# Head loops written out, and a head's four output transposes put into four blocks of keys

## The diff under test

The loops over heads on all five engines become plain Python loops, so that every head has its own instructions and every wait a constant. The four transposes of the output of head g - 1 move from block 1 of head g to blocks 2, 12, 13 and 14, one each (the last head keeps them in block 1), and VectorE divides at the end of the head instead of ahead of its first maximum. Each transpose now counts on the semaphore, and the first weighing of a head waits for an earlier division.

```diff
+TURNS_AT = (2, 12, 13, 14)
...
-            with pool.Fori(1, HEADS // 2) as i:
-                for buf in range(2):
-                    pool.wait_ge(s_pv, i * (2 * KB) + (buf - 1) * KB)
-                    load_v(i * 2 + buf, buf)
+            for g in range(2, HEADS):
+                pool.wait_ge(s_pv, (g - 1) * KB)
+                load_v(g, g % 2)
...
-            exps(0, 0, True)
-            with act.Fori(0, (HEADS - 2) // 6) as i:
-                for n in range(1, 7):
-                    exps(i * 6 + n, n, False)
-            exps(HEADS - 1, 1, False, True)
+            for g in range(HEADS):
+                exps(g, g, g == 0, g == HEADS - 1)
...
-                dve.wait_ge(s_otr, g + 1)
+                dve.wait_ge(s_otr, (g + 1) * CB)
...
                 for pair in range(PAIRS):
-                    if pair == 0 and not first:
-                        divide(g - 1, m - 1)
                     max_groups(g + 1, m + 1, pair)
                 shift_rows(g + 1, m + 1, 4)
+                if not first:
+                    divide(g - 1, m - 1)
...
                 if kb == 0:
                     pe.wait_ge(s_vhead, g + 1)
+                    after(pe, s_out, g - 1)
...
-            def turn_out(g, m):
+            def turn_out(g, m, some=range(CB)):
 
                 pe.wait_ge(s_oT, g + 1)
-                for j in range(CB):
-                    last = nc.tensor.transpose(ps[:, 6 + m % 2, j * P:(j + 1) * P],
-                                               oT[:, m % 2, j * P:(j + 1) * P], ident_sb[:, :])
-                last.then_inc(s_otr, 1)
+                for j in some:
+                    nc.tensor.transpose(ps[:, 6 + m % 2, j * P:(j + 1) * P],
+                                        oT[:, m % 2, j * P:(j + 1) * P], ident_sb[:, :]).then_inc(s_otr, 1)
...
-                    if kb == 1 and not first:
+                    if kb == 1 and last:
                         turn_out(g - 1, m - 1)
+                    if kb in TURNS_AT and not first and not last:
+                        turn_out(g - 1, m - 1, (TURNS_AT.index(kb),))
```

More of the change, by code:

```diff
@@ L294, in _ @@
             set_shift(1, 1)
[L295 to L299, removed]
-                refill(g, g // H, g % 3)
[L301 to L307, removed]
+            for g in range(3, HEADS):
+                refill(g, g // H, g % 3)
                 set_shift(g - 1, (g - 1) % 3)
@@ L942, in head @@
                 for pair in range(PAIRS):
-                    if pair == 0 and not first:
-                        divide(g - 1, m - 1)
                     max_groups(g + 1, m + 1, pair)
                 shift_rows(g + 1, m + 1, 4)
[L948 to L952, removed]
+                if not first:
+                    divide(g - 1, m - 1)
+            for g in range(HEADS - 1):
+                if g == 1:
+                    dve.wait_ge(s_memset, 11)
+                head(g, g, g == 0, loads_of(g + 1))
             def turned(c):
@@ L1334, in _ @@
             scores(0, 0, 0, 0)
[L1335 to L1342, removed]
+            for g in range(HEADS):
+                if g == 1:
+                    pe.wait_ge(s_memset, 11)
+                head(g, g, g == 0, g == HEADS - 1, loads_of(g + 1))
+            weigh(HEADS - 1, HEADS - 1, KB - 1)
+            turn_out(HEADS - 1, HEADS - 1)
             def turn_tokens(c):
```

## What the kernel has to compute

```python
# x: (2, 2048, 256); 16 heads of 16 dimensions
v = log_map(mu, layernorm(x))
q, k = proj_h(v @ Wq.T), proj_h(v @ Wk.T)        # dimension 0 from the norm of the others
vv = (v @ Wv.T) in heads
sc = (-q0 * k0 + einsum('bhqc,bhkc->bhqk', q[..., 1:], k[..., 1:])) / dh ** 0.5
out = einsum('bhqk,bhkc->bhqc', softmax(sc), vv)
x = x + layernorm(project(exp_map(mu, out @ Wo.T)))
x = x + layernorm(ffn(layernorm(x)))             # token shift, sigmoid gate, squared relu
```

## Where the time went without the edit

| | before |
|---|---|
| median of 3 runs | 1377.98 us (1375.85 to 1379.37) |
| profiled execution, its own time | 1376.5 us |
| its span | 1374.6 us |
| TensorE busy | 1201.3 us, 87% |
| ScalarE busy | 1140.9 us, 83% |
| VectorE busy | 650.7 us, 47% |
| exponentials (L566) | 1024, mean 1025 ns |
| weighing matmuls (L1276) | 4096, mean 612 ns |
| code fetched (instruction queues q8, q14) | 1.21 MB and 0.39 MB |

### Profiler output for the unedited kernel

One profiled execution on the slowest core, in us unless ns is written; L12 is line 12 of the kernel. 1 busy time (PEld: TensorE's weight loads), 2 busy tenths in 40 slices (PEclk: granted clock), 3 DMA queues, 4 the chain that ended last, 5 costly groups with the idle time before them and its releaser, 6 DMA issues.

```text
span 1374.6 us, 23398 instructions
## 1 busy us (share of the span) xinstructions
PE 1201.3 (87%) x7776; PEld 369.7 (27%) x7776; DVE 650.7 (47%) x1148; ACT 1140.9 (83%) x1390; POOL 124.9 (9%) x138
## 2 busy tenths in 40 slices
PE   0998889999979999979999799999799999877795
PEld 0443312222212222212222122222122222445563
DVE  6663433344424444333334244444344333598988
ACT  3573499999979999979999799999799999557472
POOL 2333310000000000000000000000000001130113
PEclk9999999999999999999999899999999999988997
DMA  5223201100000000000110000000000000000003
GB/s 178 53 70 106 62 25 31 34 30 24 24 25 24 24 24 24 24 25 24 34 32 29 25 23 25 24 24 24 25 24 24 24 24 1 1 1 1 0 16 107
DMA packets 33217, 45.21 MB, mean 33 GB/s; under 512 B 6727, under 2 KB 25031, under 8 KB 33095
## 3 DMA queue, kind: packets, MB, share of 16 engines
q1 hardware_dynamic: 33095, 43.61, 10.7%
HBM read 30.87 MB, written 12.58 MB: 32 GB/s over the span
## 4 chain that ended last, share of the span: by engine, by line
PE 52%; ACT 20%; DVE 12%; issue 11%; ACTq 1%; SPq 1%; POOL 1%; DMA 1%; DVEq 0%; POOLq 0%
PE ps L1276 21%; PE ps L1265 18%; ACT work L566 18%; PE ps L1200 4%; PE ps L1166 3%; PE ps L1159 3%; DVE stats L685 3%; DVE work L1052 1%; PE ps L1284 1%; DVE v_sb L1013 1%; DVE y_sb L1013 1%; DVE y_sb L729 1%; DVE v_sb L914 1%; PE ps L1152 1%; ACTq L565 1%
## 5 line engine op out<-in xcount | busy, mean ns | idle before, releaser
L566 ACT ACTIVATE work<-ps 128x1024 f32<-128x1024 f32 x1024 | 962.6, 1025 | 72.4 <-PE ps L1265 45.6
L1276 PE MATMUL ps<-work,v_head 128*32 128x512 f32 x4096 | 552.3, 612 | 0.1
L821 DVE TENSOR_REDUCE group_max<-ps 128x2 f32<-128x1024 f32 x248 | 304.1, 1226 | 199.0 <-PE ps L1200 199.0
L1265 PE MATMUL ps<-q_two,k_two 64*128 64x512 f16 x1408 | 271.0, 392 | 67.2 <-ACT work L566 46.6
L1265 PEld LDWEIGHTS ps<-q_two,k_two 64*128 64x128 f16 x1408 | 65.3, 93 | 442.6 <-ACT work L566 401.7
L922 DVE COPY square<-ps 128x512 f32<-128x512 f32 x32 | 22.1, 691 | 271.2 <-PE ps L1276 271.2
L1265 PE MATMUL ps<-parts 64*128 64x512 f16 x640 | 122.2, 386 | 14.9 <-ACT work L566 13.0
L1276 PEld LDWEIGHTS ps<-work,v_head 128*32 128x32 f32 x4096 | 80.9, 108 | 128.5 <-issue 124.1
L345 POOL TENSOR_TENSOR v_head<-v_sb,one_col 128x256 f32<-128x256 f32 x32 | 19.6, 614 | 934.9 <-PE ps L1276 934.9
L1265 PEld LDWEIGHTS ps<-parts 64*128 64x128 f16 x640 | 29.8, 92 | 185.9 <-ACT work L566 176.3
L1200 PE MATMUL ps<-group_sums,q_two 63*128 63x512 f16 x352 | 70.7, 379 | 7.6 <-DMA q_two<-q_parts 5.8
(11 more groups left out here) (148 smaller groups left out, 919.0 us busy)
## 6 DMA issues: line engine op xcount, KB each, us to landing
k_two<-k_parts SPq DMA_DIRECT2D x44, 128.0 KB
x_sb<-in_x SPq DMA_DIRECT2D x8, 512.0 KB, 8.7
out<-y_sb SPq DMA_DIRECT2D x8, 512.0 KB, 2.9
q_parts<-parts SPq DMA_DIRECT2D x16, 240.0 KB, 2.5
k_parts<-parts SPq DMA_DIRECT2D x16, 240.0 KB, 2.4
k_two<-k_parts SPq DMA_DIRECT2D x44, 64.0 KB
q_two<-q_parts SPq DMA_DIRECT2D x44, 64.0 KB
k_two<-k_parts SPq DMA_DIRECT2D x44, 60.0 KB
```

The costliest lines, as they stand in the source:

```text
L566: nc.scalar.activation(probs[:, (m * KB + kb) % RING, half * 2 * CT:(half + 1) * 2 * CT].rearrange("p (a q) -> p a q", a=2), ps[:, half * ...
L821: nc.vector.tensor_reduce(group_max[:, m % 2, j:j + CB + 1:CB], ps[:, 4:6, :], AX_X, ALU.max).then_inc(s_gmax, 1)
L1265: last = nc.tensor.matmul(ps[:, half * 2 + n, :], kT[m % 3][rows, kb * P:(kb + 1) * P], qT[m % 3][rows, half * CT:(half + 1) * CT], start= ...
L1276: last = nc.tensor.matmul(ps[c * VW:(c + 1) * VW, 6 + m % 2, :], v_head[:, m % 2, kb, :], probs[:, (m * KB + kb) % RING, c * CT:(c + 1) * ...
```

## Forecast, written ahead of the run

ScalarE's exponentials were taken to set the pace of the head stage. From 1378 us, 32 us for the stops and 4 us for the transposes came off, giving 1342 us, range 1334 to 1354 us.

## On the chip

New time over old: 0.9754, so faster.

The changed kernel takes 1343.39 us (median of 4 runs, 1342.72 to 1344.29) against 1377.08 us of the kernel before on the same chip: a ratio of 0.9754, 95% interval 0.9737 to 0.9771. That is 33.7 us less.

What follows compares the result with a forecast made beforehand.

Steps and rivals of the forecast that it cites:

- the stops: ScalarE at the loop's four jumps back: 4 x 7.7 = 31 us, with about 1 us of slow heads after them 32 us.
- the stop is code being fetched: ScalarE's unexplained idle time, four times, 25.7 us in all, read as code fetched after a jump; written-out code runs straight on.
- strongest way to the other side: Longer written-out code meets fetch stalls at more places: ten of 7.7 us would give 1423 us; chance of slower 0.03.
- The 4 us: Output transposes put apart in the head stage: 0.13 us less per head, 4 us over 30 heads.
- 0.91 us: Cost to a head of the maxima transpose and the four output transposes together, as delays of ScalarE.
- 0.78 us: Cost to a head with output transposes apart: blocks 2, 11 and 13 pay 3 x 0.26 us.
- the two delays of 0.26 and 0.65 us: ScalarE delayed in each head: 0.26 us by the single maxima transpose, 0.65 us by four output transposes together.
- a distance of 0.93 us between exponentials: ScalarE in the head stage: next exponential starts 0.93 us after the last, so 32 need 29.8 us.
- share the delay: Of neighbouring blocks 11 to 14 every second transpose should be free, a late exponential giving TensorE slack in the next block.

## Looking back

### Why the prediction was right, and where it was not

The main cause: the loops of six heads had four jumps back, and at each ScalarE, which sets the pace of the heads, stood 6.2 to 6.6 us until its code was there again. Written out, the kernel fell from 1377.1 to 1343.4 us; with ScalarE's loop alone put back it took 1376.2 us.

The prediction gave 32 us to the stops. It read them from four long heads, 38.4 us beside 30.7 us, and from ScalarE's idle time there, put down to nothing that the profile could name. That held: all 29 distances between heads are now 30.73 us, and their sum fell by 33.0 us. Loops written out with the transposes left together took 1347.1 us, 30.0 us less than before, which is the stops minus a loss that was not foreseen (below); with that loss removed as well, 1343.1 us, the loops alone account for the whole gain. That the stop is code being fetched was a guess. It is borne out by ScalarE's loop with one head per pass, which took 1343.2 us with 29 jumps: 0.17 MB came on the instruction queue that carries ScalarE's code among others, against 0.43 MB with six heads per pass. With six heads per pass two packets of code came on that queue inside each stop; with one head per pass none came in a stretch of 178 us with six jumps. The Trainium skill, "Runtime: NRT & Kernel Launch", section "Instruction fetch mechanics", says that a taken branch to code outside the small window that an engine holds has to wait for that code to come by DMA. These runs agree: the long body (578 instructions executed per pass) stops for about 6 us, the short one (98) not at all.

The prediction's strongest way to the other side, fetch stalls of the longer straight code, did not occur: ScalarE has no "issue" wait ahead of its exponentials any more, and less code was fetched than before, 1.29 against 1.60 MB on both queues.

The 4 us that the prediction gave to putting the four output transposes into separate blocks came out in size (3.7 us, 1347.1 to 1343.4 us), but not for the reason given. The reason was that together with the transpose of the maxima they cost a head 0.91 us and apart only 0.78 us. With the loops kept, the spread alone gave 1375.9 us, a ratio of 0.9993 [0.9984, 1.0003], and heads of 30.72 in place of 30.74 us: nothing. The step that failed is the 0.91 us, the two delays of 0.26 and 0.65 us. They were reckoned against a distance of 0.93 us between exponentials, taken inside an undisturbed row. But an undisturbed block takes 1.87 us, so 16 of them take 29.9 us, not 29.8; of 30.74 us only 0.8 us are left for the transposes. Apart they also cost 0.8 us (30.73 - 29.9), about as forecast: neighbouring blocks do share the delay, 0.53 us for four of them although the transposes hold TensorE for 0.21 + 3 x 0.26 = 0.99 us. Sharing only makes up for what a single transpose costs more than a quarter of four in a row: 0.26 us each, where four together take 0.59 us (364.59 to 365.18 us in the kernel before).

What the spread really bought is a delay that the written-out code had brought in and that the prediction did not see. With the transposes together, written-out heads took 30.83 us, 0.09 us more than in the loop, 2.6 us over 29 heads. Two waits then meet at the first scores of a head; with one of them moved to an earlier instruction and the transposes still together, heads took 30.73 us and the kernel 1343.1 us. So the total was right in part because a loss that was missed and a gain that was given to the wrong cause cancel. How the spread hides the meeting of the two waits stays open: in the changed kernel the first scores of a head start 0.55 us after the scores before them (358.55 to 359.10 us), and so do those of the next block (360.42 to 360.97 us), so the meeting shows no delay there.

### What to carry to other kernels

An engine's loop with a long body can pay at each jump back: here ScalarE stood about 6 us with 578 instructions per pass and not at all with 98; where the limit lies between them was not measured. Look for idle time put down to "issue" at equal distances, and for packets of an instruction queue inside it. Either write the loop out or make its body short: here one head per pass did as well as no loop. Where TensorE and ScalarE run almost without slack, two waits at one instruction can matter, here 0.09 us of each head, and moving work between blocks brought no more than that loss; so look at the waits before moving the work.

### What the runs showed of the hardware that was not expected

The stop is followed by a slow stretch. Windows of the kernel before around its first jump (columns: length, busy time of TensorE, its weight loads, VectorE, ScalarE and GpSimd, granted clock, share and GB/s of the DMA):

```profile
391.00:395.00 4.00, 1.05 (x10) 0.12 (x2) 0.00 (x0) 0.15 (x1) 0.00 (x0) 1.00 0.24 64
395.00:397.50 2.50, 0.01 (x1) 0.00 (x0) 0.00 (x0) 0.00 (x0) 0.00 (x0) 0.80 0.39 105
397.50:402.00 4.50, 3.35 (x14) 0.44 (x14) 0.69 (x1) 3.16 (x4) 0.61 (x1) 0.50 0.21 63
402.00:405.00 3.00, 3.00 (x22) 0.89 (x24) 0.52 (x2) 1.99 (x3) 0.00 (x0) 0.78 0.03 10
405.00:411.00 6.00, 5.86 (x46) 1.26 (x42) 3.16 (x4) 6.00 (x7) 0.00 (x0) 1.00 0.00 0
```

After TensorE had done next to nothing from 391.7 to 398.6 us, its granted clock was 0.50 (1.2 of 2.4 GHz) from 397.5 to 402 us, and eight weighing matmuls took 1.93 us where they take 1.06 us. So a stop of 6.4 us made a head 7.7 us longer, and the next one up to 1.1 us.

Engines pay unlike prices for a jump: 5.9 to 7.0 us on ScalarE (578 instructions executed per pass), 2.4 to 3.0 us on TensorE (some 2830, weight loads included), 0.26 to 0.29 us on VectorE in the kernel before (174), and nothing that shows on ScalarE with 98. Why ScalarE's stop is longer than TensorE's, whose body is the longer one, stays open.
